# A graph attention, linear attention and mixture-of-experts layer on one core: spreads of the second attention's scores, weight turns, expert choice and row transfers put in another order

## The diff under test

- Start: the turns of row tiles 4 to 7 and 8 to 9 stand one key block later (`SPAN_AT`), ahead of the key features of the block before; the two products that fill `w2x` stand one key group earlier on VectorE (8 and 9 in place of 9 and 10).
- Between the attentions: `aR` comes first. The turns of the upper weights, the turned bias, the router sums (now summed over the six pieces on VectorE, in the first layer's maxima, then one matmul) and the product `wuR` go between the steps of the second attention, with their ScalarE copies.
- After it: the experts are chosen from logits that are not yet scaled by the row norm, which is positive; the scale is applied later, ahead of the exponential. ScalarE forms all normed rows before it takes up the exponential's table. The importance is summed over the tiles on VectorE and is two matmuls in place of ten, between two halves of the 28 filling turns.
- Expert loop: the sends of a group are queued one group later behind the fetches (4 in place of 3). For the last group the turn of the hidden rows precedes the second product of the group before.

```diff
-        wuoT = at("wuoT", 92960, [P, 2, KD, C2])
+        wuoT = [at(f"wuoT{k}", (104320, 7680)[k], [P, KD, C2]) for k in range(2)]
...
-        SPAN_AT = {0: SPANS[1], 2: SPANS[2]}
+        SPAN_AT = {1: SPANS[1], 3: SPANS[2]}
...
-        for k in range(2):
-            reserve("wuT", k, 0), reserve("wuT", k, 1)
-        reserve("rsum")
-        reserve("b2T")
...
+        reserve("wuT", 0), reserve("wuT", 1), reserve("wuT", 2)
+        reserve("wuR")
...
-            for a in range(NP_ + 3):
+            for a in range(NP_ + 4):
                 if a < NP_:
                     fetch_rows(a)
-                if a >= 3:
-                    send_rows(a - 3, 0), send_rows(a - 3, 1)
+                if a >= 4:
+                    send_rows(a - 4, 0), send_rows(a - 4, 1)
...
+                if j == 2:
+                    root(3, slice(8, NT))
...
-            act.wait_ge(g_in, 16)
-            act.wait_ge(router_in, 16)
-            for k in range(2):
-                for m in range(2):
-                    b = finished(act, "wuT", k, m)
-                    nc.scalar.activation(wuoT[:, k, 3 * m:3 * m + 3, :], b[:, 0:3 * C2].rearrange("p (m c) -> p m c", m=3),
-                                         ACT.Copy).then_inc(free("wuT", k, m), 1)
-            nc.scalar.activation(lr[:, NT, :], finished(act, "rsum")[:, 0:EM], ACT.Copy).then_inc(free("rsum"), 1)
-            of_columns = finished(act, "b2T")[0:C2, 0:H2 * P].rearrange("p (k t) -> p k t", k=H2)[:, :, 0]
-            nc.scalar.activation(b2c[:, :], of_columns, ACT.Copy).then_inc(free("b2T"), 1)
             for h in range(H2):
                 rows_out("aR", (), h, a2_row[h])
-            b = finished(act, "wuR")
-            step(nc.scalar.activation(wuo_raw[:, :, D:DE], b[0:C2, 0:2 * EM].rearrange("p (k e) -> p k e", k=2), ACT.Copy))
-            nc.scalar.sem_inc(free("wuR"), 1)
-            nc.scalar.activation(wuo_hi[:, :, :], wuo_raw[:, :, :], ACT.Copy).then_inc(g_hi_done, 1)
...
+                if i in (6, 7):
+                    b = finished(act, "wuT", i - 6)
+                    nc.scalar.activation(wuoT[i - 6][:, 0:KD - 1, :], b[:, 0:(KD - 1) * C2].rearrange("p (m c) -> p m c", c=C2),
+                                         ACT.Copy).then_inc(free("wuT", i - 6), 1)
+                if i == 8:
+                    b = finished(act, "wuT", 2)
+                    for k in range(2):
+                        nc.scalar.activation(wuoT[k][:, KD - 1, :], b[:, k * C2:(k + 1) * C2], ACT.Copy)
+                    nc.scalar.activation(lr[:, NT, :], b[:, 2 * C2:2 * C2 + EM], ACT.Copy)
+                    of_columns = b[0:C2, 2 * P:(2 + H2) * P].rearrange("p (k t) -> p k t", k=H2)[:, :, 0]
+                    nc.scalar.activation(b2c[:, :], of_columns, ACT.Copy).then_inc(free("wuT", 2), 1)
+                if i == 13:
+                    act.wait_ge(g_in, 16)
+                    b = finished(act, "wuR")
+                    step(nc.scalar.activation(wuo_raw[:, :, D:DE], b[0:C2, 0:2 * EM].rearrange("p (k e) -> p k e", k=2), ACT.Copy))
+                    nc.scalar.sem_inc(free("wuR"), 1)
+                if i == 14:
+                    nc.scalar.activation(wuo_hi[:, :, :], wuo_raw[:, :, :], ACT.Copy).then_inc(g_hi_done, 1)
...
+                if t == NT - 1:
+                    root(5, slice(0, 6))
                 if t >= 2:
                     squares(t - 2)
-                if t == NT - 1:
-                    root(5, slice(0, 6))
             squares(NT - 1)
+            normal_rows(0)
             root(6, slice(6, NT))
+            for t in range(1, NT):
+                normal_rows(t)
             nc.scalar.activation(warm[:, 0:1], eps_c[:, :], ACT.Exp)
-            for t in range(4):
-                normal_rows(t)
...
-            for t in range(4, NT):
-                normal_rows(t)
...
-                if c == 9:
+                if c == 8:
...
-                if c in (9, 10):
-                    e = c - 9
+                if c in (8, 9):
+                    e = c - 8
...
+            dve.wait_ge(router_in, 16)
+            dve.wait_ge(mean_done, 2)
+            nc.vector.tensor_reduce(out=rw_sum[:, :], in_=rw_raw[:, :, :].rearrange("p k e -> p e k"), op=ALU.add,
+                                    axis=AX.X).then_inc(rw_sum_done, 1)
...
+                if t == NT - 1:
+                    root_end(ROOTS[0])
                 if t:
                     sums(t - 1)
-                if t == NT - 2:
+                if t == NT - 3:
                     root_begin(ROOTS[0])
-            root_end(ROOTS[0])
-            root_begin(ROOTS[1])
-            root_end(ROOTS[1])
 
             def over_e(v):
                 return v.unsqueeze(2).broadcast_to([P, NT, E])
 
             step(nc.vector.tensor_tensor(pm[:, :, :], over_e(lgs[:, :, E]), lr[:, NT, 0:E].unsqueeze(1).broadcast_to([P, NT, E]), ALU.mult))
             step(nc.vector.tensor_tensor(prob[:, :, :], lgs[:, :, 0:E], pm[:, :, :], ALU.add))
-            step(nc.vector.tensor_tensor(prob[:, :, :], prob[:, :, :], over_e(rs2[:, :]), ALU.mult))
             step(nc.vector.tensor_reduce(out=r10[:, :], in_=prob[:, :, :], op=ALU.max, axis=AX.X))
-            nc.vector.tensor_tensor(pm[:, :, :], prob[:, :, :], over_e(r10[:, :]), ALU.subtract).then_inc(logits_done, 1)
-            dve.wait_ge(logits_done, 1)
+            step(nc.vector.tensor_tensor(pm[:, :, :], prob[:, :, :], over_e(r10[:, :]), ALU.subtract))
...
-            step(nc.vector.scalar_tensor_tensor(out=gate[:, :, :], in0=one, scalar=-3.0e38, in1=pm[:, :, :], op0=ALU.mult, op1=ALU.add))
...
+            rest = pick[:, 0, :, :]
+            step(nc.vector.scalar_tensor_tensor(out=rest, in0=one, scalar=-3.0e38, in1=pm[:, :, :], op0=ALU.mult, op1=ALU.add))
+            root_begin(ROOTS[1])
+            step(nc.vector.tensor_reduce(out=r10[:, :], in_=rest, op=ALU.max, axis=AX.X))
+            step(nc.vector.tensor_tensor(two, rest, over_e(r10[:, :]), ALU.is_ge))
...
+            root_end(ROOTS[1])
...
+            nc.vector.tensor_tensor(pm[:, :, :], pm[:, :, :], over_e(rs2[:, :]), ALU.mult).then_inc(logits_done, 1)
...
+            dve.wait_ge(soft_exp, 1)
+            step(nc.vector.tensor_reduce(out=r10[:, :], in_=prob[:, :, :], op=ALU.add, axis=AX.X))
+            step(nc.vector.reciprocal(r10[:, :], r10[:, :]))
+            step(nc.vector.tensor_tensor(prob[:, :, :], prob[:, :, :], over_e(r10[:, :]), ALU.mult))
+            nc.vector.tensor_reduce(out=run[:, :], in_=prob[:, 0:NT - 1, :].rearrange("p t e -> p e t"), op=ALU.add,
+                                    axis=AX.X).then_inc(prob_done, 1)
...
+                if a == NP_ - 1:
+                    turned_hidden(a)
...
                 ins.then_inc(full("k", hf, c, m), 1)
+                x_turned(SPAN_AT.get(j, ()))
                 if j:
                     if j == 1:
                         pe.wait_ge(k_consts_in, 16 * K_CONST)
                     k_features(j - 1)
...
-            aggregate("agg", 0, H1, lambda st, h: h1[:, st, h, :], S1, 5, 2)
-
-
-            pe.wait_ge(g_in, 16)
-            for k in range(2):
-                for m in range(2):
-                    b = take(pe, "wuT", k, m)
-                    for j in range(3):
-                        ins = nc.tensor.transpose(b[:, j * C2:(j + 1) * C2], wuo_raw[:, k, (3 * m + j) * P:(3 * m + j + 1) * P],
-                                                  ident[0:C2, 0:C2])
-                    ins.then_inc(full("wuT", k, m), 1)
-            pe.wait_ge(router_in, 16)
-            pe.wait_ge(mean_done, 2)
-            b = take(pe, "rsum")
-            for m in range(KD):
-                ins = mm(b[:, 0:EM], ones[:, :], rw_raw[:, m, :], m == 0, m == KD - 1)
-            ins.then_inc(full("rsum"), 1)
-            b = take(pe, "b2T")
-            for k in range(H2):
-                ins = nc.tensor.transpose(b[0:C2, k * P:(k + 1) * P], b2_r[:, k * C2:(k + 1) * C2], ident[:, :])
-            ins.then_inc(full("b2T"), 1)
+            aggregate("agg", 0, H1, lambda st, h: h1[:, st, h, :], S1, 5, 2, lambda h, st: None)
+
+
             pe.wait_ge(dots_done, 2)
             for h in range(H2):
                 spread_row("aR", (), h, scol[:, h, :])
-            evacuated_all(pe, "wuT")
-            b = take(pe, "wuR")
-            for k in range(2):
-                for m in range(KD):
-                    ins = mm(b[0:C2, k * EM:(k + 1) * EM], wuoT[:, k, m, :], rw_raw[:, m, :], m == 0, m == KD - 1)
-            ins.then_inc(full("wuR"), 1)
+            pe.wait_ge(router_in, 16)
+            pe.wait_ge(mean_done, 2)
+
+            def upper_weights(k):
+                if k == 0:
+                    pe.wait_ge(g_in, 16)
+                b = take(pe, "wuT", k)
+                for m in range(KD - 1):
+                    ins = nc.tensor.transpose(b[:, m * C2:(m + 1) * C2], wuo_raw[:, k, m * P:(m + 1) * P], ident[0:C2, 0:C2])
+                ins.then_inc(full("wuT", k), 1)
+
+            def last_weights():
```

(81 more changed lines are left out.)

## What the kernel has to compute

```python
xn = layernorm(x)                                   # x: 1250 x 768, 21,250 edges
# graph branch: norm, two attention convolutions (4 heads of 192, 2 heads of 96), then one linear map
out1 = gat_conv(norm(xn), src, dst, W1, a_src1, a_dst1, b1)
out2 = gat_conv(out1, src, dst, W2, a_src2, a_dst2, b2)
x = x + concat([xn, out2]) @ Wu + bu + linear_attention(xn)   # 12 heads of 64, 32 features
# expert branch: 8 experts, hidden 256, the best 2 of each token
y = layernorm(x)
probs = softmax(y @ router_w.T)
topk_probs, topk_idx = top_k(probs, 2)
balance = (1 + 0.1 * (probs.sum(axis=0) - 1) + 0.01)[topk_idx]
gates = topk_probs / balance; gates = gates / gates.sum(-1)
out = x + sum_k gates[k] * (silu(y @ w1[topk_idx[k]].T) @ w2[topk_idx[k]].T)

def gat_conv(x, src, dst, W, a_src, a_dst, bias):
    h = x @ W                                       # by heads
    e = leaky_relu((h * a_src).sum(-1)[src] + (h * a_dst).sum(-1)[dst], 0.2)
    ee = exp(e - segment_max(e, dst)[dst])
    return segment_sum(ee * h[src], dst) / segment_sum(ee, dst) + bias
```

## Baseline

| | |
|---|---|
| median of 3 runs | 995.39 us (994.85 to 998.35) |
| the profiled execution | 1001.23 us, span 999.5 us, mean TensorE clock 0.969 |
| TensorE matmul busy | 912.8 us (91%) |
| VectorE busy | 617.4 us (62%) |
| GpSimd busy | 424.9 us (43%) |
| ScalarE busy | 395.8 us (40%) |
| chain that ended last | PE 55%, DVE 23%, DMA 7%, issue 6%, ACT 5%, POOL 2% |

### Its profile

One profiled execution on the slowest core, in us unless ns is written; L12 is line 12 of the kernel. 1 busy time (PEld: TensorE's weight loads), 2 busy tenths in 40 slices (PEclk: granted clock), 3 DMA queues, 4 the chain that ended last, 5 costly groups with the idle time before them and its releaser, 6 DMA issues.

```text
span 999.5 us, 14050 instructions
## 1 busy us (share of the span) xinstructions
PE 912.8 (91%) x5092; PEld 778.3 (78%) x5092; DVE 617.4 (62%) x1216; ACT 395.8 (40%) x604; POOL 424.9 (43%) x317
## 2 busy tenths in 40 slices
PE   3899899999999999999989889989878679999994
PEld 3798786686767799999989789887878667677762
DVE  7668995902046613249999798969998772222221
ACT  2434340114234300024876766636885731112210
POOL 3028887888888888500000000000000016666663
PEclk9899899979999999999999999989999879999998
DMA  9996479324224534980123010040602946777774
GB/s 316 230 161 128 83 159 347 65 1 88 8 0 91 101 46 80 270 248 2 54 11 120 1 51 4 1 158 2 221 1 103 394 164 103 121 126 129 131 128 54
DMA packets 87394, 112.44 MB, mean 112 GB/s; under 512 B 40534, under 2 KB 66365, under 8 KB 87327
## 3 DMA queue, kind: packets, MB, share of 16 engines
q0 software_dynamic: 39088, 39.84, 27.3%
q1 hardware_dynamic: 47373, 69.34, 21.8%
q10 hardware_dynamic: 866, 2.36, 0.6%
HBM read 80.02 MB, written 31.49 MB: 112 GB/s over the span
## 4 chain that ended last, share of the span: by engine, by line
PE 55%; DVE 23%; DMA 7%; issue 6%; ACT 5%; POOL 2%; SPq 1%; POOLq 0%; DVEq 0%; ACTq 0%
PE bank L1771 47%; DVE pbuf L1491 5%; DVE pbuf L1530 5%; PE bank L2039 4%; DVE sb_before L1393 4%; DMA ygot<-y_d,fetch 3%; PE bank L1782 3%; DMA keyrow<-key_d 2%; DVE junk_k L1267 2%; ACT vbuf L1000 1%; POOL out L758 1%; ACT pbuf L1005 1%; DVE h L1511 1%; DMA y_d<-yrow 1%; DMA a_row<-s_d 1%
## 5 line engine op out<-in xcount | busy, mean ns | idle before, releaser
L693 POOL DMA_INDIRECT table<-match_n,slot_ix x168 | 279.3, 1663 | 96.2 <-issue 49.1
L2039 PE MATMUL bank<-h,pbuf 128*128 128x197 f32 (+1 forms) x1160 | 180.6, 314 | 21.4 <-DVE pbuf L1530 20.7
L2039 PEld LDWEIGHTS bank<-h,pbuf 128*128 128x128 f32 x1160 | 171.8, 190 | 29.9 <-DVE pbuf L1530 27.6
L758 POOL DMA_INDIRECT out<-orow,send x54 | 84.9, 1572 | 58.0 <-DVE orow L1756 47.1
L1267 DVE SCALAR_TENSOR_TENSOR junk_k<-keyrow,key,sb_before 128x384 uint8<-128x384 f32 x168 | 92.7, 614 | 18.1 <-DMA keyrow<-key_d 18.0
L1756 DVE TENSOR_SCALAR orow<-bank,gates 128x384 f32<-128x384 f32 x54 | 33.4, 618 | 110.6 <-PE bank L1771 91.1
L1393 DVE CUSTOM_DVE_ANT_0 sb_before<-a_row,pen 128x1280 bf16<-128x1280 f32 x60 | 89.5, 1492 | 15.2 <-DMA a_row<-s_d 6.6
L1005 ACT ACTIVATE pbuf<-pbuf 128x1280 f32<-128x1280 f32 x58 | 73.7, 1270 | 47.1 <-DVE pbuf L1491 47.0
L1771 PE MATMUL bank<-xnT_hi,w_hi 128*128 128x512 f32 (+1 forms) x216 | 84.6, 392 | 2.6 <-DVE xnT_lo L1184 1.7
L1530 DVE SCALAR_TENSOR_TENSOR pbuf<-pbuf,cnt 128x1280 f32<-128x1280 f32 x58 | 85.8, 1485 | 0.0
L1771 PE MATMUL bank<-w_hi,xnT_hi 128*128 128x384 f32 x240 | 82.2, 342 | 0.0
(11 more groups left out here) (367 smaller groups left out, 1689.1 us busy)
## 6 DMA issues: line engine op xcount, KB each, us to landing
keyrow<-key_d SPq DMA_DIRECT2D x28, 384.0 KB
cnt<-table POOLq DMA_DIRECT2D x20, 320.0 KB, 10.1
f_all<-in_w1T SPq DMA_DIRECT2D x8, 768.0 KB, 9.2
f_all<-in_w2T SPq DMA_DIRECT2D x8, 768.0 KB, 12.2
u_row<-m_d POOLq DMA_DIRECT2D x8, 640.0 KB, 6.2
w_raw<-in_kqvT SPq DMA_DIRECT2D x4, 1152.0 KB
acc_d<-ubuf SPq DMA_DIRECT2D x20, 192.0 KB, 2.3
x<-acc_d SPq DMA_DIRECT2D x10, 384.0 KB, 6.3
```

The source lines that it names most:

```text
L693: pool.indirect_dma_start(table[i], bass.IndirectOffsetOnAxis(ap=slot_ix[:, g:g + 1], axis=0), match_n[:, g:g + 1], None, compute_op=ALU.a ...
L758: pool.indirect_dma_start(half_rows, bass.IndirectOffsetOnAxis(ap=send[:, hf, a:a + 1], axis=0), orow[a % 3][:, hf * HALF:(hf + 1) * HALF] ...
L2039: ins = nc.tensor.matmul(b[:, d * stride:d * stride + v.shape[-1]], score[:, dt // 2, dt % 2 * P:(dt % 2 + 1) * P], v, start=st == 0 and d ...
```

## Forecast, written ahead of the run

Limits differed by stage: VectorE between the attentions, ScalarE's chain before the expert loop, TensorE in it. Terms 5.0 + 2 + 4 + 0.7 + 2 = 13.7 us took 995.4 to 981.7 us, shaded to 983 us, range 977 to 990 us.

## Measured

Change in run time: -1.3%.

The changed kernel takes 985.59 us (median of 4, 985.17 to 986.11) against 996.87 us for the kernel before, measured beside it (median of 4, 994.85 to 1001.39): 11.3 us less, ratio 0.9873 with a 95% interval of 0.9846 to 0.9901. Repeated in a later run it took 983.77 us against 996.10 us, ratio 0.9871 (0.9851 to 0.9892).

What follows compares the result with a forecast made beforehand.

Steps and rivals of the forecast that it cites:

- Score row first: Between the attentions: with the spread first, VectorE's whole wait for the copied score row goes, 5.0 us.
- the moved work at little or nothing: Between the attentions: the moved turns and copies fall where VectorE is the limit, at no cost or little.
- Fetches that lead by a group: Expert loop: fetches queued behind one send fewer take 4 us off TensorE's 4.6 us of waits for fetched rows.
- The opposite fear: Expert loop: later sends hold the output rows, 1 us more in each of 27 groups, about 1009 us; slower: chance 0.03.
- Normed rows: Before the expert loop: the table load leaves ScalarE's path and the first row goes out earlier, about 2 us.
- The last group's turn: End of the expert loop: the reordered turn fills part of a 1.57 us gap, saving 0.7 us.
- The start: Kernel start: half of TensorE's 3.9 us wait for the products of w2x comes off, 2 us in the sum.
- The priced wait of 3.9 us for w2x: Kernel start: TensorE's wait for the products of w2x, half of which should come off.
- the edge table, which the forecast had named as what might set the end of this stage: Kernel start: the edge table may set the stage's end once the w2x wait shrinks; left open, no size given.

## Looking back

### Why the prediction was right, and where only its sum was

The forecast was 983 us, in a range of 977 to 990 us, and faster by over 0.5%; measured were 985.59 us against 996.87 us. The main cause is waits on the path of the slowest engine that the new order took away, in three places of like size: 4.2 us in attention one, from a spacing of ScalarE's copies that the forecast didn't have at all (with it alone undone the kernel took 0.9925 times the kernel before in place of 0.987); some 4 us at the start, from products of w2x formed one key group earlier; and 2.5 us by the times, 3.5 to 5.3 us by the traces, in the expert loop, from fetches that lead by a group. The score row of layer two, the largest term of the forecast, lost its wait of 5.0 us, but with that part alone the kernel before gained 0.5 us. With the score row's 0.5 us these come to some 11 us. The mechanisms were mostly read rightly, and the total was right by luck: the term left out and the one priced too low at the start stood in for the score row's net value, which was priced too high, and for two small terms that gave nothing.

- **Score row first, priced at 5.0 us, the moved work at little or nothing.** The wait was read rightly, its net value was not. The wait went in full: 5.02 us before, none after, in every trace with this part. That the moved work (weight turns, their copies and `wuR`) is free was wrong. From the first block of attention two to the final product the kernel before took 65.4 us; thirteen traces with the part took 65.9 to 68.5 us, about 66.0 us in six of them. With this part alone on the kernel before, that stage took 68.1 us and the time was 995.62 us against 996.10 us, a gain of 0.5 us (ratio 0.9962 to 1.0001). The two traces give 2.3 us net (5.0 us less, 2.7 us more). Where the stage is long, the granted clock falls inside it: 0.79 over 724 to 732 us, and 68.4 us, in one trace of the changed kernel; 1.00 and 66.0 us in another. In all seven traces with such a fall it begins within 1 us of the end of `wuR`, 24 matmuls of 10 columns that now stand inside the stage. That points to the moved product, but it isn't shown: no run moved the turns without it, there is one trace of the kernel before, and no run took this part out of the changed kernel.
- **Copies of the first head's sums, not in the sum.** The edit copies the five PSUM banks after steps 1, 3 and 4 of the second head in place of 1, 2 and 3. It was in the change and was passed over. With it alone undone, attention one was 4.2 us longer (162.6 us for 158.4 us), with VectorE 4.9 us idle for ScalarE's blocks (4.9 us in the kernel before too), and the kernel took 0.9925 times the kernel before in place of 0.987. This is the weakest step of the forecast: a term as large as the priced ones was left out, and the score row's lost value hid it.
- **Fetches that lead by a group, 4 us of 4.6 us.** Right in kind, and in size by the traces. The 23 periods from the fourth group's turn to the last's went from 144.4 us to 139.1 us, each now 6.05 us. With the old sends in the changed kernel they took 142.6 and 143.9 us, and the time was 986.22 us against 983.77 us on one chip. The waits of 4.6 us for fetched rows were a fair measure of it. The opposite fear, output rows held back by later sends (19.6 us of waits before), didn't come true: VectorE waited 17.6 us for them in one execution of the changed kernel and 21.6 us in another, with every period at 6.05 us in both.
- **Normed rows, 2 us.** 1.3 us: from the final product to the first expert product 48.4 us before, 48.3 us with that part put back, 46.9 to 47.3 us in the eleven traces with the part. It is then given back at the first expert group, whose 12 products took 4.42 to 4.54 us in eight of eleven traces with the part, and 2.85 us before, because TensorE's granted clock stood near 0.6 there (0.62 over 802 to 806.5 us; within it 3.4 us at the lower level of 1.2 GHz). Up to the fourth group's turn nothing is left of the gain: 62.8 us from the final product before, 63.4 us changed, 63.0 us with that part put back. The times show none either: ratio 0.9849 with it put back, 0.9871 with it. The saved table load is 1.28 us in the chain. The Trainium skill, "ScalarE: Activation LUTs", section "What ACT_TABLE_LOAD costs", gives about 1283 ns for the load and about 1380 ns for a drain; the load agrees with the trace, while the drain has no place in it, as the root that follows a load in the changed kernel starts 0.01 us after its end (774.60 + 1.28, then 775.89).
- **The last group's turn, 0.7 us saved.** Wrong in sign. TensorE ends 0.9 us earlier, but the scaled rows of the group before come later, so its sends push those of the last group back: 13.8 us from TensorE's last product to the end, against 12.2 us with the turn put back. It costs 0.7 us.
- **The start, 2 us.** Too small, and credited to the wrong wait. The priced wait of 3.9 us for w2x didn't halve: it was 3.7 to 5.4 us in seven traces that start as the changed kernel does, and 7.5 us in its own first one. There TensorE came to it 6.8 us sooner (106.2 us in place of 113.0 us, 4.3 us of it from a shorter wait for normed rows) and the products only 3.1 us sooner (113.7 us for 116.9 us), and behind it the clock stood at 0.50 for some 6 us. Attention one nevertheless began at 495.0 us in the mean of the eight traces with the new start, against 501.3 and 500.4 us in two with the old start and 500.2 us in one with only the products put back. TensorE took up w2x at 111.3 us in the mean of the eight, at 115.1 to 116.9 us in the three. So the products one group earlier are worth about 5 us by the traces, less by the times (ratio 0.9908 with them put back, 0.9873 and 0.9871 with them, about 3.6 us). The row turns set a block later gave nothing: put back, the start was 496.1 us, with 0.2 us of wait for w2x, and the ratio was 0.9838. TensorE then stood 4.3 us near 431 us for the edge table, which the forecast had named as what might set the end of this stage. Without them and the last group's reorder the kernel took 981.48 us against 983.77 us, so they may cost a little; their ranges overlap.

The Trainium skill, "TensorE: Matmul & The Clock Gate", section "Part 1: The HAM clock gate", says that the clock falls to 1.2 GHz after idle time and that where it turns varies from run to run. The 7.5 us of idle time with 0.50 behind it agree; the falls around 210 us and inside attention two, with TensorE busy ahead of them, do not fit, and are told below.

What stays open: the stage differences of the two traces sum to 16.1 us and the medians to 11.3 us. The profiled execution of the kernel before was 4.4 us above its median, which covers most of it, and which of its stages was long isn't known. The low clock as a whole isn't what differs: it averaged 0.971 over 17 executions of the kernel before and 0.970 over 5 of the changed kernel beside them.

### What to carry to other kernels

Price every hunk of a change, small ones first: copies moved by one step in attention one were worth 4.2 us, as much as any part that had been priced. A wait that goes is not yet time that goes: the 5.0 us wait left every trace with the spread first, and that part alone gained 0.5 us. When work is moved off one engine's wait into a stage "with slack", compare that stage's length before and after, not its idle time. And where a queue carries both prefetches and results, try letting the prefetches lead by one more buffer: here each of 23 groups then took 6.05 us, where some had taken up to 7.5 us.

### What was not expected of the hardware

TensorE's granted clock was low even in a stretch with no wait at all. In each of the fourteen traces it stood at 0.5 for 10 to 17 us between 203 and 228 us, with TensorE busy for all of it. The changed kernel in three stretches (length, PE busy, PEld, DVE, ACT, POOL, granted clock, DMA share, GB/s):

```profile
196.00:204.00 8.00, 8.00 (x32) 5.83 (x31) 4.01 (x17) 2.64 (x4) 6.78 (x5) 1.00 0.24 3
204.00:224.00 20.00, 20.00 (x95) 18.13 (x94) 0.00 (x0) 0.00 (x0) 16.64 (x12) 0.61 0.30 35
224.00:232.00 8.00, 8.00 (x29) 5.78 (x28) 0.00 (x0) 3.84 (x11) 6.78 (x5) 0.91 0.44 61
```

What TensorE did there is the same in all fourteen: it left products of 512 columns (at full clock) for one run of 84 matmuls of 64 columns and 3 turns, from 204.0 us in the changed kernel; the clock fell inside that run, at 208.4 us here, and rose again only some us after wide products had returned (220.9 us, then 225.5 us). Inside attention two the falls followed the 24 matmuls of 10 columns of `wuR`. No experiment changed either run of narrow matmuls, so that they are the cause is not shown. Shorter falls, each costing 1.7 to 2.5 us where TensorE had work, changed place between traces of nearly the same program: near 112 us around the wait for w2x, near 430 us around a wait of 4 us for the edge table, inside attention two at 724 us, at the first expert group. Summed over a trace (span times the share of clock not granted) the low clock came to 26.0 to 31.2 us, and to 31.2 us in the kernel before. A stage of one trace can therefore be off by 2 us from this alone: in two runs of the same program, with the old sends, the first expert product took 2.85 us in one trace and 4.54 us in the other.
